# Cross-attention and feed-forward layers on eight cores: the norm weight's route and the first weight pieces

### What does this kernel compute?

```python
# x: 8 x 128 x 512, ctx: 8 x 128 x 512, float32
x = x + xattn0(layernorm(x), ctx, mask)    # 32 heads of 128
x = x + ffn0(layernorm(x))                 # int8 product, 512 x 512
x = x + xattn1(layernorm(x), ctx, ctx)     # 32 heads of 16, 8 key heads
x = x + ffn1(layernorm(x))                 # with LoRA

def xattn0(hidden, kv, mask):              # the stage in which the change acts
    xn = hidden * rsqrt(mean(hidden**2) + EPS) * ln_weight
    q, k, v = xn @ w_q.T, kv @ w_k.T, kv @ w_v.T       # 512 -> 4096 each
    p = softmax(where(mask, q @ k.T + position_bias, -inf))
    return hidden + (p @ v) @ w_out.T
```

### What was edited?

The norm weight is fetched as one row, ahead of x, into partition 0; a product with a row of ones spreads it into a PSUM bank, which VectorE reads in place of the spread copy. The product stands between two runs of warming products (8 and 8), and 5 more come behind the transposes of the normalised x: 21 in place of 22. ScalarE and VectorE treat the normalised x's transpose ahead of the first k piece. The first six pieces are rounded, subtracted and multiplied in four quarters of 512 columns, each with its own semaphore count, and TensorE takes all three terms of a quarter before the next. The mask goes behind the first q piece, and the first position bias behind the second.

```diff
@@ -55 +55 @@
 PIECES += [("wkv", 0), ("wq1", 0), ("wo1", 0), ("w1", 0)]
 L0_PIECES = [p for p in PIECES if p[0] in "qkvo"]
 SPLIT_PIECES = PIECES
+QUARTERED = PIECES[0:6]
 def hi_on(piece):
@@ -68 +69 @@
-KEEP_START = 22
+KEEP_START = [8, 8, 5]
 KEEP_UNITS = [0, 1, 0]
 KEEP_TAIL = [7, 1]
...
...
@@ -206 +208 @@
             return raw_in[i % N_RAW], 16 * (i // N_RAW + 1)
         def place(sems, engine_of, piece):
-            same = [p for p in SPLIT_PIECES if engine_of(p) == engine_of(piece)]
+            same = [p for p in SPLIT_PIECES if p not in QUARTERED and engine_of(p) == engine_of(piece)]
             return sems[engine_of(piece)], same.index(piece) + 1
         def hi_ready(piece):
+            if piece in QUARTERED:
+                return quarter_hi, DC * (PIECES.index(piece) + 1)
             return (w1_hi, DC) if piece[0] == "w1" else place(hi_sem, hi_on, piece)
         def lo_ready(piece):
+            if piece in QUARTERED:
+                return quarter_lo, DC * (PIECES.index(piece) + 1)
             return place(lo_sem, lo_on, piece)
         def slot_free(piece):
@@ -251 +257 @@
             return bank[:, :].rearrange("p (c n) -> p c n", c=DC)
+        QUARTERS = [slice(c * GC, (c + 1) * GC) for c in range(DC)]
         HALVES = [slice(e * D // 2, (e + 1) * D // 2) for e in range(2)]
         PAIRS = [slice(e * DC // 2, (e + 1) * DC // 2) for e in range(2)]
@@ -273 +280 @@
                        {"wkv": wkv, "wq1": wq1, "wo1": wo1, "w1": w1T}[piece[0]])
                 sp.dma_start(source(piece), src).then_inc(raw_in[i % N_RAW], 16)
+            sp.dma_start(row_b[0:1, :], lnw.unsqueeze(0)).then_inc(lnw_in, 16)
             sp.dma_start(y[:, :], x).then_inc(x_in, 16)
             sp.dma_start(craw[:, :, :], ctxT).then_inc(c_in, 16)
             load(("k", 0))
-            sp.dma_start(row_b, lnw.partition_broadcast(P)).then_inc(lnw_in, 16)
             load(("v", 0))
+            load(("q", 0))
             sp.dma_start(mask8[:, :].bitcast(U32), mask).then_inc(mask_in, 16)
-            load(("q", 0))
             for piece in PIECES[3:]:
                 load(piece)
                 if piece[0] == "k" and piece[1] > 1:
                     load_bias(piece[1] - 1)
-                if piece == ("k", 1):
+                if piece == ("q", 1):
                     load_bias(0)
                 if piece == ("o", G - 3):
                     load_bias(G - 1)
@@ -310 +317 @@
             pool.wait_ge(ident0, 1)
             pool.affine_select(out=ident[:, :], in_=ident[:, :], compare_op=ALU.not_equal, fill=1.0,
                                base=0, pattern=[[-1, P]], channel_multiplier=1).then_inc(ident_done, 1)
+            pool.memset(one[:, :], 1.0).then_inc(one_set, 1)
             pool.wait_ge(ident_done, 1)
             pool.tensor_copy(identb[:, :], ident[:, :]).then_inc(ident_done, 1)
@@ -398 +406 @@
             def hi(piece):
                 act.wait_ge(*landed(piece))
+                if piece in QUARTERED:
+                    for cols in QUARTERS:
+                        copy(part(piece, 0)[:, cols], source(piece)[:, cols], quarter_hi)
+                    return
                 if slot_free(piece):
                     act.wait_ge(*slot_free(piece))
                 if piece[0] == "wkv":
@@ -446 +458 @@
             act.wait_ge(c_in, 16)
             copy(cT[0][:, :, :], craw[:, :, :], c_hi)
-            hi(("k", 0))
             act.wait_ge(xt_done, 1)
             copy(xT[0][:, :, :], pX[:, :].rearrange("p (c n) -> p c n", c=DC), x_hi)
+            hi(("k", 0))
             hi(("v", 0))
             evac_k(0)
             hi(("q", 0))
@@ -580 +592 @@
             def weights(piece):
                 return [chunks(piece, i) for i in range(2)]
+            def project_quarters(bank, m, g, meanwhile):
+
+                w, first = weights((m, g)), DC * PIECES.index((m, g))
+                stat, hi, lo = (xT, x_hi, x_lo) if m == "q" else (cT, c_hi, c_lo)
+                pe.wait_ge(hi, 1)
+                for c in range(DC):
+                    for a, b in TERMS:
+                        pe.wait_ge((quarter_hi, quarter_lo)[b], first + c + 1)
+                        if a:
+                            pe.wait_ge(lo, 1)
+                        mm = pe.matmul(bank[:, :], stat[a][:, c, :], w[b][:, c, :], start=(c + a + b == 0),
+                                       stop=(c == DC - 1 and b == 1))
+                    if c == 1 and meanwhile:
+                        meanwhile()
+                mm.then_inc(done[m], 1)
+
             def project(m, g, meanwhile=None):
                 bank, read = {"k": (pK, k_out), "q": (pQ, q_out), "v": (pV, v_out)}[m]
                 wait(pe, read, g)
+                if (m, g) in QUARTERED:
+                    project_quarters(bank, m, g, meanwhile)
+                    return
                 pe.wait_ge(*hi_ready((m, g)))
                 if m == "q":
                     pe.wait_ge(x_hi, 1)
@@ -662 +693 @@
                     .then_inc(lora_done, 1)
             pe.wait_ge(ident_done, 2)
-            for _ in range(KEEP_START):
-                pe.matmul(pA[:, :].rearrange("p (i n) -> p i n", i=GH), identb[:, :],
-                          identb[:, :].unsqueeze(1).to_broadcast([P, GH, P]), start=True, stop=True)
+            def warm(n):
+                for _ in range(n):
+                    pe.matmul(pV[:, :].rearrange("p (i n) -> p i n", i=GH), identb[:, :],
+                              identb[:, :].unsqueeze(1).to_broadcast([P, GH, P]), start=True, stop=True)
+
+            warm(KEEP_START[0])
+            pe.wait_ge(one_set, 1)
+            pe.wait_ge(lnw_in, 16)
+            pe.matmul(pA[:, :], one[0:1, :].to_broadcast([1, P]), row_b[0:1, :], start=True, stop=True)\
+                .then_inc(lnw_spread, 1)
+            warm(KEEP_START[1])
             pe.wait_ge(xn_done, 1)
             transposes(pX, lambda c: xn[:, c * P:(c + 1) * P], xt_done)
+            warm(KEEP_START[2])
             project("k", 0)
             pe.wait_ge(y_init, 1)
@@ -888 +928 @@
                 dve.tensor_tensor(dst, src, hi.bitcast(F32), ALU.subtract).then_inc(said, 1)
             def split(piece):
+                if piece in QUARTERED:
+                    for c, cols in enumerate(QUARTERS):
+                        dve.wait_ge(quarter_hi, DC * PIECES.index(piece) + c + 1)
+                        sub_hi(part(piece, 1)[:, cols], source(piece)[:, cols], part(piece, 0)[:, cols], quarter_lo)
+                    return
                 if hi_on(piece) == "dve":
                     dve.wait_ge(*landed(piece))
                     if slot_free(piece):
@@ -919 +964 @@
             dve.tensor_scalar(h, y[:, :], mv[0][:, 0:1], rs[0][:, :], ALU.subtract, ALU.mult).then_inc(h_done, 1)
             dve.wait_ge(h_done, 1)
             dve.wait_ge(r2_done, 1)
-            dve.wait_ge(lnw_in, 16)
-            dve.scalar_tensor_tensor(xn[:, :], h, r2[:, :], row_b, ALU.mult, ALU.mult).then_inc(xn_done, 1)
-            split(("k", 0))
+            dve.wait_ge(lnw_spread, 1)
+            dve.scalar_tensor_tensor(xn[:, :], h, r2[:, :], pA[:, :], ALU.mult, ALU.mult).then_inc(xn_done, 1)
             dve.wait_ge(x_hi, 1)
             sub_hi(xT[1][:, :, :], chunked(pX), xT[0][:, :, :], x_lo)
+            split(("k", 0))
             split(("v", 0))
             dve.wait_ge(mask_in, 16)
```

More of the change, by code:

```diff
@@ L109, in build_program @@
         ident, identb = sb("ident", [P, P], F32), sb("identb", [P, P], BF16)
-        mhalf = sb("mhalf", [P, 1], F32)
+        mhalf, one = sb("mhalf", [P, 1], F32), sb("one", [P, 1], F32)
         block8, block = sb("block8", [P, KVH], F32), sb("block", [P, KVH // 2], F32)
@@ L167, in build_program @@
                                                                       "bias_in")]
-        stored = sem("stored")
+        stored, lnw_spread = sem("stored"), sem("lnw_spread")
+        quarter_hi, quarter_lo = sem("quarter_hi"), sem("quarter_lo")
         hi_sem = {e: sem(f"hi_{e}") for e in ("act", "dve")}
@@ L172, in build_program @@
         ident0, ident_done, half_set = sem("ident0"), sem("ident_done"), sem("half_set")
-        block_chain = sem("block_chain")
+        one_set, block_chain = sem("one_set"), sem("block_chain")
         mb_done, masked = sem("mb_done"), sem("masked")
```

### What did one profiled run look like?

The page is one execution under the profiler, slowest core; times in us unless marked ns, Lnnn a source line. Parts: engine busy times, 40 slices in busy tenths (PEclk is TensorE's granted clock), DMA queues, the critical chain, the costliest instruction groups (busy, mean ns, idle before and its releaser), DMA issues.

```text
span 187.0 us, 2470 instructions; the slowest of 8 cores (183.7 to 187.0 us)
## 1 busy us (share of the span) xinstructions
PE 167.4 (89%) x889; PEld 132.2 (71%) x889; DVE 141.1 (75%) x162; ACT 126.4 (68%) x213; POOL 45.0 (24%) x46
## 2 busy tenths in 40 slices
PE   5949999899999999999999997996596398999994
PEld 2337868687788888888888875874494247599953
DVE  0557577979998889889889989997705479887472
ACT  2157768999959979979969568976435044798110
POOL 2700200500200200400400110400908387546010
PEclk9987999999999999999999999999969669999999
DMA  6999999999999999999999999967970000000001
GB/s 137 244 277 344 324 336 329 307 324 314 326 301 348 333 329 338 340 316 338 349 319 324 340 326 356 308 217 133 190 286 0 0 0 4 0 0 4 0 0 58
DMA packets 7931, 42.64 MB, mean 228 GB/s; under 512 B 1136, under 2 KB 1392, under 8 KB 3312
## 3 DMA queue, kind: packets, MB, share of 16 engines
q1 hardware_dynamic: 7920, 42.49, 71.8%
HBM read 42.22 MB, written 0.26 MB: 227 GB/s over the span
## 4 chain that ended last, share of the span: by engine, by line
DMA 28%; PE 21%; DVE 20%; ACT 15%; issue 8%; POOL 5%; SPq 1%; DVEq 0%; ACTq 0%
DMA raw<-in_w 23%; DVE w_lo L888 11%; ACT w_hi L396 7%; DMA spare<-in_lnw 5%; PE pK L575 4%; ACT Pr L435 3%; POOL w_lo L356 3%; PE pX L818 3%; POOL w_lo L348 2%; PE pY L842 2%; PE pV L575 1%; PE pQ L803 1%; DVE raw L985 1%; DVE Pr L949 1%; PE pV L803 1%
## 5 line engine op out<-in xcount | busy, mean ns | idle before, releaser
L888 DVE TENSOR_TENSOR w_lo<-raw,w_hi 128x2048 fp32r<-128x2048 f32 x32 | 76.6, 2398 | 10.6 <-ACT w_hi L396 10.5
L396 ACT ACTIVATE w_hi<-raw 128x2048 fp32r<-128x2048 f32 (+1 forms) x39 | 68.5, 1756 | 16.5 <-DMA raw<-in_w 16.1
L364 POOL TENSOR_TENSOR pb<-pb,mb 128x512 f32<-128x512 f32 x8 | 15.1, 1885 | 94.6 <-DMA pb<-in_pos_bias 94.6
L356 POOL TENSOR_TENSOR w_lo<-raw,w_hi 128x512 fp32r<-128x512 f32 x12 | 15.1, 1282 | 10.6 <-ACT w_hi L396 10.6
L435 ACT ACTIVATE Pr<-S,nmax 128x128 f32<-128x128 f32 x32 | 12.4, 391 | 2.2 <-DVE nmax L944 2.2
L575 PE MATMUL pK<-w_hi,cT_hi 128*128 128x512 f32 (+1 forms) x36 | 11.0, 434 | 2.1 <-POOL w_lo L348 2.1
L575 PE MATMUL pK<-w_hi,cT_lo 128*128 128x512 f32 (+1 forms) x36 | 10.5, 420 | 0.0
L575 PE MATMUL pK<-w_lo,cT_hi 128*128 128x512 f32 (+1 forms) x36 | 10.2, 408 | 0.2 <-DVE w_lo L888 0.2
L575 PE MATMUL pV<-w_hi,cT_hi 128*128 128x512 f32 x32 | 9.7, 425 | 0.0
L575 PE MATMUL pV<-w_lo,cT_hi 128*128 128x512 f32 x32 | 8.8, 395 | 0.5 <-DVE w_lo L888 0.5
L634 PEld LDWEIGHTS pA<-PT,V 128*128 128x128 f32 x64 | 8.2, 191 | 1.1 <-ACT PT L396 0.7
(11 more groups left out here) (258 smaller groups left out, 340.2 us busy)
## 6 DMA issues: line engine op xcount, KB each, us to landing
raw<-in_w SPq DMA_DIRECT2D x32, 1024.0 KB, 12.7
pb<-in_pos_bias SPq DMA_DIRECT2D x8, 256.0 KB, 13.0
spare<-in_ffn_w SPq DMA_DIRECT2D x1, 1024.0 KB, 14.4
raw<-in_wq SPq DMA_DIRECT2D x1, 1024.0 KB, 9.6
raw<-in_wo SPq DMA_DIRECT2D x1, 1024.0 KB, 10.6
raw<-in_w1T SPq DMA_DIRECT2D x1, 1024.0 KB, 12.8
raw<-in_wkv SPq DMA_DIRECT2D x1, 768.0 KB, 11.7
y<-in_x SPq DMA_DIRECT2D x1, 256.0 KB, 3.7
```

What stands on the lines that cost most here:

```text
L356: ins = pool.tensor_tensor(part(piece, 1)[:, c * n:(c + 1) * n], src[:, c * n:(c + 1) * n], part(piece, 0)[:, c * n:(c + 1) * n].bitcast(F ...
L364: pool.tensor_tensor(bias, bias, mb[:, :].unsqueeze(1).to_broadcast([P, GH, P]), ALU.add)\
L396: act.activation(dst, src, ACT.Copy).then_inc(said, 1)
L888: dve.tensor_tensor(dst, src, hi.bitcast(F32), ALU.subtract).then_inc(said, 1)
```

### How fast was the old version?

| | |
|---|---|
| time, median of three runs | 188.0 us (187.14 to 188.38) |
| the profiled execution's own time | 188.94 us |
| its span on the slowest core | 187.0 us (cores: 183.7 to 187.0) |
| busy: TensorE, VectorE, ScalarE | 167.4, 141.1, 126.4 us |
| read from HBM | 42.22 MB |

### What was predicted before the run?

The prediction took transfers to bound the front and the eight head groups behind it. Its terms, 0.8 - 0.4 + 0.75, gave about 1.2 us won, carried to the end: 186.8 us expected, range 184.9 to 188.8 us.

### Faster or slower?

The kernel now needs 1.3% less time.

The changed kernel takes 185.53 us, the kernel before 187.94 us, medians of nine runs each: a ratio of 0.9873, 95% interval 0.9838 to 0.9908, or 2.4 us won. A second set on another chip gave 0.9882 (0.9786 to 0.9979). Four of the experiments, and one of the changed kernel's nine runs (202.62 us), ran while the chip was disturbed (the kernel before took 200.5 us beside those four), so their times are not compared.

The account below looks back on a forecast made before the run.

Parts of the forecast that it names:

- within 1%: Whole kernel: time within 1% of the kernel before, chance 0.52; faster by over 1% had 0.36, slower 0.12.
- The transfers move by about 1.2 us: Front: 0.8 us for fewer bytes, minus 0.4 for an issue, plus 0.75 for slow early flow; about 1.2 us won.
- 256 KB less: Front transfers: 128 copies of a 2 KB row no longer fetched, worth 0.8 us at 330 GB/s.
- one issue more: Front, ahead of x: one more transfer issue, costing 0.38 us, counted as 0.4 us.
- half of a shortfall at the start: From 5 to 10 us: 232 GB/s, about 0.5 MB or 1.5 us short; half, 0.75 us, credited to the spread row.
- Nothing else at the front is time won: First 35 us: earlier engine work mostly lengthens the next transfer's queue wait; the 1.2 us carries through to the end.
- the deep queue behind the front: Weight transfers queued several deep: one whose slot came free at 26.00 us landed 13.10 us later.
- xn and the first k projection come 3 to 4 us earlier: Front: without the norm weight's 9.01 us wait, normalised x, its transposes and first k projection come 3 to 4 us earlier.
- The quarters are only a cost: First six pieces: quarters add 0.6 us of ScalarE each, free while ScalarE waits for transfers.
- The way to slower, 190.4 us: 30 to 50 us, ScalarE busy 19.06 of 20: six surcharges, 3.6 us, delay slots and transfers; slower by over 1%, chance 0.12.

Follow-up runs that it names:

- the repeat: The changed kernel itself, unedited, run again on another chip beside the later runs: ratio 0.9882 (0.9786 to 0.9979) to the kernel before; second k bank read at 26.80 us.

### Why was the prediction partly right, and what carried the gain?

The prediction expected 186.8 us, 1.2 us won, with 184.9 to 188.8 us as its range; the kernel took 185.53 us. The side and the range held. The size was off by half, and "within 1%" was called likelier than the 1.27% that were won. That it came this close is partly luck: the one gain in its sum, that of the transfers, was sized well, but moved alone the transfers brought little of it to the end.

The main cause, as measured: the gain needs the norm weight's row and the quarters together. Three things hold TensorE's first products: the wait for the norm weight, the rounding of whole pieces, and a clock that falls while TensorE waits. The change takes all three away, and each kernel that goes at only one of them wins little. The norm weight's row with all else of the change but the quarters, and the first k piece ahead of the transpose of x as before, took 0.9969 of the time before (0.9932 to 1.0006); the quarters alone 0.9978 (0.9941 to 1.0014); twelve more warming products alone 0.9976 (0.9939 to 1.0012); the whole change 0.9873 (0.9838 to 0.9908). None of the three intervals reaches the change's, which was measured on another chip; on the chip of the first two the change took 0.9882, but of three runs, with an interval (0.9786 to 0.9979) too wide to part them.

On that chip the slowest core ended at 185.4 us before and 183.4 us with the change, the median core at 183.4 and 182.2 us. So about 1.2 of the 2.0 us were won on the typical core, and the rest because the slowest core lies closer to it. The row without quarters won 0.4 us on the median core and 0.2 us on the slowest, though in its trace the median core reached the second k bank (ScalarE's reading of the second group's k projection) as early as with the change, 1.9 us ahead of the kernel before. A lost clock is one part of that: in five of its eight compared runs the slowest core had a mean clock under 0.967, and in its trace a core that idled 3.26 us for a late piece and its whole rounding fell to half clock and ended at 185.3 us, where one that idled 2.07 us and kept its clock ended at 182.0. It is not the whole: with more warming no core lost the clock at the front, and the slowest core still took 184.7 us. The change has quarters ready when TensorE asks, idles 0.2 to 0.9 us at a time there, and none of 16 cores lost the clock at the front; of the kernel before, 12 of 16 did.

Point by point:

- *The transfers move by about 1.2 us (256 KB less, one issue more, half of a shortfall at the start).* Right, for the transfers. On one chip the change had the first 2 MB of what both kernels fetch 1.3 us earlier, the first 4 MB 1.3 us and the first 10 MB 0.9 us; with the quarters alone the same marks moved by 0.1 us at most. The least sure term, the shortfall, held too: from 5 to 10 us 290 GB/s flowed instead of 232, and with the 128 copies put back into the change the first 2 MB came 1.4 us later, 0.6 us more than their bytes take at 330 GB/s.
- *Nothing else at the front is time won, since earlier work only makes the next transfer wait longer in the queue; what the transfers win is carried to the end.* This is the step that failed, on both sides. The row without quarters moved the transfers as far as the change did (the first 2 MB 1.3 us earlier, the first 10 MB 0.9 us) and won 0.6 us in the time, 0.4 us on its median core: the transfers alone do not bring their 1.2 us to the end. With the quarters and the same transfers the time fell by 2.2 to 2.4 us, because TensorE's start was held by idle time and by its clock as well. The prediction took the deep queue behind the front for a rule of the front itself. Behind it TensorE is as nearly filled (50.00 of 50 us busy from 50 to 100 us after, 49.79 before) as the transfers are, which is the likely reason that the change's lead lasts: in its traces 1.9 to 2.2 us at the second k bank, 1.7 to 2.7 us at the eighth.
- *The clock was left out.* The stretches of the kernel before held it: 0.79 from 10 to 15 us and 0.87 from 15 to 20 us, behind 3.22 us of idle TensorE. The prediction read the wait for the norm weight as a wait alone, and not as the loss of the clock behind it. That loss is not the whole gain either: more warming kept the clock on all of 16 cores and won 0.45 us, as the pieces' arrival and their whole rounding then held TensorE.
- *xn and the first k projection come 3 to 4 us earlier.* Half right: xn came 3.9 us earlier (11.57 to 7.67 us, median of cores), the first reading of the k bank only 1.6 us (17.35 to 15.72). Eight warming products stand ahead of xn's transposes, and ScalarE held the k piece behind them.
- *The quarters are only a cost, 0.6 us of ScalarE a piece, and free.* Mis-sized and misjudged: four quarters in a row take 2.19 us against 1.91 for the whole piece, so 0.28 us (a quarter alone takes 0.63 us, but behind another 0.55). And they are one of the parts that the gain needs: without them (and with the k piece first) the change won 0.6 us instead of 2.2 to 2.4.
- *The way to slower, 190.4 us, by ScalarE's surcharges delaying the slots.* Did not come: ScalarE was busy 19.35 of 20 us from 30 to 50 us, and the transfers flowed at 339 GB/s there instead of 320.

What stays open: the exact shares. By the medians of the slowest core's span the row won 0.2 us and the quarters 0.8 us, where the ratios say 0.6 and 0.4 us, so neither size is sure. The ratios of the row and the quarters alone add up to 0.53%, the change wins 1.27%; the gap of 0.74% is only a little more than the three intervals together leave (about 0.63%, as the root of the sum of their squares). That each part alone falls short is shown; that the two are worth more than their sum is likely, and why, without the quarters, so little of the row's lead at the front is left at the end is not shown. The new places of the mask and the first bias were not tried alone (they stood in the kernel with the row and no quarters, which won 0.6 us), and what the 256 KB cost in time with all else changed was seen at the front only (1.0 us, or 0.4 against the repeat).

### What carries over to other kernels?

Where all cores must finish, read the spread of the cores and their granted clocks before the median: a change put the median core 1.9 us ahead at the front and won 0.6 us, as most of that lead was gone at the end and the slowest core was in five of eight runs one with a lower clock. A lead at the front is worth what is left of it at the end, so read it there too. Ahead of TensorE's first dense work, count its idle time and everything that holds it, such as a broadcast operand, a whole piece to be rounded, or the next transfer; here, taking one away handed the wait to the next. A deep transfer queue says that earlier work is not won behind the front, and nothing of the front itself.

### What did the runs show of the hardware?

- The clock is lost by each core for itself: in one run of one program (the row without quarters), two cores of eight were granted 0.5 at the front, behind 1.86 and 3.26 us of idle, and three others idled 2.0 to 2.8 us and kept it.
- The granted clock reads 1.00 from the start of a trace, but in the change eight warming products from 7.47 us on take 3.21 us, and five from 10.95 us on take 1.24 us: the pace of the products shows half clock until about 10 us, ahead of the first record. The Trainium skill's TensorE: Matmul & The Clock Gate says, under "What's actually happening", that the slow clock is the default and activity releases it; the trace agrees, 0.40 us a product and then 0.25.
- Spreading a 2 KB row over 128 partitions by a float32 product takes two passes, 2.07 us at the slow clock (1.25 us at the full one, on a core of the kernel with the row and no quarters), in place of 9.01 us from issue to landing for the same row fetched 128 times behind 1.5 MB of other transfers.
